# A causal mask carried by constant rows of the score operands instead of by mask products and selects, in a two-layer transformer block on one core

## The edit

Rows of the operands that the terms leave unused now hold constants. In layer 0 rows 96 and 97 are for the maximum and 26 rows from 98 on for the mask, one for each block of 5 positions of a tile; in layer 1 the maximum has rows 48 and 49, and 43 mask rows, for blocks of 3 positions, begin at row 85. In a mask row keys and queries hold powers of two: their product is -2^21 (layer 0) or -2^26 (layer 1) and beyond where the key is later than the query, and at most 2^-5 or 2^-24 in size elsewhere. The products on diagonal tiles read all 128 rows; the product with `maskb` is gone, and for the second row tile the 256 columns of keys become two products of 128, of which only the diagonal one reads the mask rows. Layer 1's `E` products read the mask rows on the diagonal too, so that `clear` is left out in layer 1 and the product with the values waits for ScalarE; layer 0 keeps `clear`. The maximum is two rows of each head instead of 16 with selectors, written over zeros that a transfer places beforehand. Layer 1's terms are stacked by one transfer for all 16 heads, not one for each half. The filler products go from 57 and 46 to 55 and 17, and the written orders of all engines are changed (not shown).

```diff
-MAXROW = (96, 80)
-ZEROROWS = slice(48, 80)
+MAXROW = (96, 48)
+MASKROW = (98, 85)
+BLOCK = (5, 3)
+STEP, LEAK = (26, 50), (5, 24)
+FIRST, EARLIER = (52, 50), (74, 76)
...
+    t = np.arange(T)
+    blk = [t % TILE // n for n in BLOCK]
+    pos = [t % TILE % n for n in BLOCK]
+    for layer in range(2):
+        keys = c[:, NC + 2 * layer * T:NC + (2 * layer + 1) * T]
+        queries = c[:, NC + (2 * layer + 1) * T:NC + (2 * layer + 2) * T]
+        keys[MAXROW[layer]:MAXROW[layer] + 2] = 1.0
+        for b in range(blk[layer].max() + 1):
+            row = MASKROW[layer] + b
+            keys[row] = np.where(blk[layer] == b, 2.0 ** (STEP[layer] * pos[layer] - FIRST[layer]), 0.0)
+            own = -2.0 ** (FIRST[layer] - LEAK[layer] - STEP[layer] * pos[layer])
+            queries[row] = np.where(blk[layer] == b, own, np.where(blk[layer] < b, -2.0 ** EARLIER[layer], 0.0))
...
-EARLY, LATE = 57, 46
+EARLY, LATE = 55, 17
...
-        "c": ("C", range(12), range(12)),
+        "c": ("C", range(12), ()),
...
-        "q": ("STACK", (0, 2), (0, 2)),
-        "k": ("STACK", (1, 3), (1, 3)),
+        "q": ("STACK", (0, 2), (0,)),
+        "k": ("STACK", (1, 3), (1,)),
...
-                sp.wait_ge(sel_made, 1)
-                sp.dma_start(KS[0][1][96:112, :, :], KS[0][0][96:112, :, :]).then_inc(sel_in, 16)
-                for p in range(2):
-                    sp.dma_start(KS[1][p][80:96, :, :], KS[0][0][96:112, :, :]).then_inc(sel_in, 16)
-                sp.wait_ge(w_pool, 1)
-                for p in range(2):
-                    for tile_ in (QS[1][p], KS[1][p]):
-                        sp.dma_start(tile_[ZEROROWS, :, :], zrow[:, :].rearrange("p (a t) -> p a t", a=1)
-                                     .broadcast_to([32, NH, T])).then_inc(sel_in, 16)
+            def constant_rows(layer, p, o):
+                r = MAXROW[layer] + 2 * o
+                tiles = (KS, QS)[o]
+                if layer == 0:
+                    src = tiles[0][0][r:128, :, :]
+                else:
+                    sp.wait_ge(rows_made, 1)
+                    src = rows_c[r:128, o:o + 1, :].broadcast_to([128 - r, NH, T])
+                sp.dma_start(tiles[layer][p][r:128, :, :], src).then_inc(rows_set[layer][p], 16)
...
 
                 half, o = k // 2, k % 2
+                heads = slice(0, NH) if it.layer else slice(8 * half, 8 * half + 8)
                 if it.before(2).real and it.before(2).layer == it.layer:
-                    ready(sp, "E", it.before(2), 6 * half + 5)
+                    ready(sp, "E", it.before(2), 11 if it.layer else 6 * half + 5)
                 dst = (QS, KS)[o][it.layer][it.par]
                 done = stacked[half][it.par]
+                row = MAXROW[it.layer]
+                if it.n == 0 and k == 0:
+                    sp.wait_ge(w_pool, 3)
+                if o == 0:
+                    zeros = zrow[:, :].rearrange("p (a t) -> p a t", a=1).broadcast_to([2, heads.stop - heads.start, T])
+                    sp.dma_start(dst[row:row + 2, heads, :], zeros).then_inc(done, 16)
                 if it.layer == 0:
                     if o == 0:
                         gone(sp, "W", it, half)
                     else:
                         sp.wait_ge(k_low, 2 * it.m + half + 1)
                     for r, term in enumerate(TERMS[0]):
-                        sp.dma_start(dst[L * r:L * r + L, 8 * half:8 * half + 8, :],
+                        sp.dma_start(dst[L * r:L * r + L, heads, :],
                                      parts[:, it.par, 2 * o + term[o], 512 * half:512 * half + 512]).then_inc(done, 16)
                 else:
                     sp.wait_ge(split_l, 2 * it.m + o + 1)
                     for r, term in enumerate(TERMS[1]):
-                        sp.dma_start(dst[HD * r:HD * r + HD, 8 * half:8 * half + 8, :],
-                                     parts1[64 * half:64 * half + 64, it.par, o, term[o], :]).then_inc(done, 16)
+                        sp.dma_start(dst[HD * r:HD * r + HD, heads, :], parts1[:, it.par, o, term[o], :]).then_inc(done, 16)
+                if it.n == 0 and k == 3:
+                    constant_rows(0, 1, 0)
+                    constant_rows(0, 1, 1)
+                elif 1 <= it.n < 5 and k == 3:
+                    constant_rows(1, (it.n - 1) // 2, (it.n - 1) % 2)
 
             def max_rows(it, half):
                 gone(sp, "MT", it, half)
                 row = MAXROW[it.layer]
-                dst = QS[it.layer][it.par][row:row + MAXROWS, 8 * half:8 * half + 8, :]
-                sp.dma_start(dst, mT[:, it.par, half:half + 1, :].broadcast_to([MAXROWS, 8, T]))\
-                    .then_inc(max_in[half][it.par], 16)
+                dst = QS[it.layer][it.par][row:row + 2, 8 * half:8 * half + 8, :]
+                sp.dma_start(dst, mT[:, it.par, half:half + 1, :]).then_inc(max_in[half][it.par], 16)
...
-                mm(ps[:, OB, :], identb[:, :], maskb[:, :, :].rearrange("p h t -> p (h t)"), start=True, stop=True)
+                mm(ps[:, OB, :].rearrange("p (a t) -> p a t", a=4), identb[:, :],
+                   identb[:, :].rearrange("p (a t) -> p a t", a=1).broadcast_to([128, 4, 128]), start=True, stop=True)
...
             def scores_for_max(it, k):
                 u, r = k // 3, k % 3
-                rows = MAXROW[it.layer]
-                if k in (0, 6):
+                rows = MASKROW[it.layer]
+                if k == 0 or k == 6 and it.layer == 0:
                     pe.wait_ge(stacked[k // 6][it.par], stacked_count(it))
-                if it.n == 0 and k == 0:
-                    pe.wait_ge(w_pool, 4)
-                elif it.n == NB and k == 0:
-                    pe.wait_ge(sel_in, 16 * 7)
+                if it.m < 2 and k == 0:
+                    if it.n == 0:
+                        pe.wait_ge(w_pool, 3)
+                    pe.wait_ge(rows_set[it.layer][it.par], 32 if it.n else 1)
                 free("M", it, k)
                 dst = ps[:, S1[k % 2], :]
                 if r == 0:
                     for j in range(4):
-                        mm(dst[:, j * TILE:(j + 1) * TILE], head(QS, it, 4 * u + j, rows, slice(0, TILE)),
-                           head(KS, it, 4 * u + j, rows, slice(0, TILE)), start=(j == 0), stop=False)
-                    last = mm(dst, identb[:, :], maskb[:, :, :].rearrange("p h t -> p (h t)"), start=False, stop=True)
-                else:
+                        last = mm(dst[:, j * TILE:(j + 1) * TILE], head(QS, it, 4 * u + j, 128, slice(0, TILE)),
+                                  head(KS, it, 4 * u + j, 128, slice(0, TILE)), start=True, stop=True)
+                else:
                     for j in range(2):
                         h = 4 * u + 2 * (r - 1) + j
-                        mm(dst[:, j * T:(j + 1) * T], head(QS, it, h, rows, slice(TILE, T)),
-                           head(KS, it, h, rows, slice(0, T)), start=(j == 0), stop=False)
-                    last = mm(dst.rearrange("p (h t) -> p h t", h=2)[:, :, TILE:T], identb[:, :], maskb[:, 0:2, :],
-                              start=False, stop=True)
+                        mm(dst[:, j * T:j * T + TILE], head(QS, it, h, rows, slice(TILE, T)),
+                           head(KS, it, h, rows, slice(0, TILE)), start=True, stop=True)
+                        last = mm(dst[:, j * T + TILE:(j + 1) * T], head(QS, it, h, 128, slice(TILE, T)),
+                                  head(KS, it, h, 128, slice(TILE, T)), start=True, stop=True)
                 last.then_inc(full[S1[k % 2]], 1)
 
             def transpose_max(it, half):
@@ -977,31 +1013,39 @@
 
             def scores_for_exp(it, k):
                 u, r = k // 3, k % 3
-                rows = MAXROW[it.layer] + MAXROWS
+                rows = MASKROW[it.layer]
+                masked = 128 if it.layer else rows
                 if k in (0, 6):
                     pe.wait_ge(max_in[k // 6][it.par], 16 * it.half + 16)
-                    if it.n == 0:
-                        pe.wait_ge(sel_made, 1)
-                    elif it.n == 1:
-                        pe.wait_ge(sel_in, 16 * 7)
                 free("E", it, k)
                 b = S2[k % 2]
                 if r < 2:
                     for j in range(2):
                         h = 4 * u + 2 * r + j
-                        last = mm(ps[:, b, j * T:(j + 1) * T], head(KS, it, h, rows, slice(0, TILE)),
-                                  head(QS, it, h, rows, slice(0, T)), start=True, stop=True)
+                        if it.layer == 0:
+                            last = mm(ps[:, b, j * T:(j + 1) * T], head(KS, it, h, rows, slice(0, TILE)),
+                                      head(QS, it, h, rows, slice(0, T)), start=True, stop=True)
+                            continue
+                        mm(ps[:, b, j * T:j * T + TILE], head(KS, it, h, 128, slice(0, TILE)),
+                           head(QS, it, h, 128, slice(0, TILE)), start=True, stop=True)
```

(103 more changed lines are left out.)

14 lines of the change are left out of this document (3 added, 11 removed).

## The program it belongs to

```python
# layer 0, latent 32 per head
att = jnp.einsum('bhql,bhkl->bhqk', q_for_k, k_lat) * L ** (-0.5)
causal = jnp.tril(jnp.ones((T, T), dtype=bool))
att = jnp.where(causal[None, None], att, -jnp.inf)
att = jax.nn.softmax(att, axis=-1)
y_lat = jnp.einsum('bhqk,bhkl->bhql', att, v_lat)
...
# layer 1, head size 8
scores = jnp.einsum('bhqd,bhkd->bhqk', q, k) / math.sqrt(hd)
scores = jnp.where(causal[None, None], scores, jnp.asarray(-10000.0, scores.dtype))
probs = jax.nn.softmax(scores, axis=-1)
ctx = jnp.einsum('bhqk,bhkd->bhqd', probs, v)
...
x = _layernorm(x + _L0_attn_ref(...), axis=-1)
x = _layernorm(x + _L0_ffn_ref(...), axis=-1)
x = _layernorm(x + _L1_attn_ref(...), axis=-1)
x = _layernorm(x + _L1_ffn_ref(...), axis=-1)
```

## Baseline

| | before |
|---|---|
| time, median of 3 (range) | 460.22 us (458.68 to 460.5) |
| the profiled execution: its time, its span | 463.39 us, 461.8 us |
| mean granted TensorE clock | 0.979 |
| busy: PE, PEld, DVE, ACT, POOL | 92%, 63%, 66%, 59%, 46% |
| chain that ended last, by engine | PE 52%, DVE 7%, SPq 6%, ACT 4%, issue 3%, DMA 2%, POOL 1% |
| PE matmuls, mean traffic | 3688, 68 GB/s |

### Its profile

The page is one execution under the profiler, slowest core; times in us unless marked ns, Lnnn a source line. Parts: engine busy times, 40 slices in busy tenths (PEclk is TensorE's granted clock), DMA queues, the critical chain, the costliest instruction groups (busy, mean ns, idle before and its releaser), DMA issues.

```text
span 461.8 us, 10543 instructions
## 1 busy us (share of the span) xinstructions
PE 423.5 (92%) x3688; PEld 291.9 (63%) x3688; DVE 303.6 (66%) x824; ACT 274.7 (59%) x599; POOL 213.1 (46%) x359
## 2 busy tenths in 40 slices
PE   3989999989999999999989899999999989999884
PEld 3546655656675765755756576676777767677552
DVE  3477766685768687865785868856676646675221
ACT  4534367825857557478185455846768656667622
POOL 1724245814746546455263242553647434545420
PEclk9989999979999999999999999999999979999998
DMA  5956442404512517125056222222322222221000
GB/s 157 158 108 89 87 97 65 109 2 71 99 32 61 107 39 136 44 51 89 16 111 98 57 60 57 53 61 61 83 60 57 69 66 48 51 52 34 13 13 12
DMA packets 52473, 31.60 MB, mean 68 GB/s; under 512 B 6539, under 2 KB 52118, under 8 KB 52374
## 3 DMA queue, kind: packets, MB, share of 16 engines
q1 hardware_dynamic: 52134, 30.93, 32.5%
q10 hardware_dynamic: 288, 0.01, 0.0%
HBM read 6.40 MB, written 2.10 MB: 18 GB/s over the span
## 4 chain that ended last, share of the span: by engine, by line
PE 52%; DVE 7%; SPq 6%; ACT 4%; issue 3%; DMA 2%; POOL 1%; ACTq 0%; POOLq 0%; DVEq 0%
SPq L515 6%; PE ps L1012 5%; PE ps L1089 5%; PE ps L992 4%; PE ps L963 4%; PE ps L1099 3%; PE ps L901 3%; PE ps L1095 2%; PE ps L997 2%; PE ps L1015 2%; PE ps L957 2%; DVE nm L1300 2%; PE ps L965 2%; PE ps L959 2%; DMA QS<-mT 2%
## 5 line engine op out<-in xcount | busy, mean ns | idle before, releaser
L738 ACT ACTIVATE prob<-ps 128x512 f32<-128x512 f32 x192 | 107.9, 595 | 33.8 <-PE ps L992 25.1
L603 POOL TENSOR_SCALAR_AFFINE_SELECT prob<-prob 128x256 f32<-128x256 f32 (+1 forms) x192 | 90.9, 489 | 68.8 <-ACT prob L738 67.0
L1300 DVE TENSOR_REDUCE nm<-ps 128x2 f32<-128x512 f32 x128 | 85.8, 685 | 28.6 <-PE ps L965 27.9
L963 PE MATMUL ps<-KS,QS 96*128 96x256 bf16 (+1 forms) x256 | 49.6, 277 | 4.4 <-DVE nm L1300 1.6
L992 PE MATMUL ps<-QS,KS 112*128 112x256 bf16 (+1 forms) x256 | 46.4, 278 | 4.8 <-DMA QS<-mT 2.3
L608 POOL TENSOR_TENSOR rstd<-ve,neghalf 128x2 f32<-128x2 f32 x32 | 23.1, 723 | 59.0 <-DVE nmean L1318 59.0
L1296 DVE TENSOR_REDUCE nm<-ps 128x4 f32<-128x512 f32 x64 | 43.8, 684 | 7.1 <-PE ps L959 6.3
L1012 PE MATMUL ps<-prob,vaug 128*32 128x256 f32 x512 | 41.3, 390 | 0.6 <-POOL prob L603 0.5
L965 PE MATMUL ps<-maskb,identb 128*128 128x256 bf16 x128 | 35.4, 277 | 0.0
L590 POOL TENSOR_TENSOR ks<-tb,cst 128x512 f32<-128x512 f32 x16 | 20.3, 1270 | 32.3 <-ACT tb L694 32.2
L901 PE MATMUL ps<-xT,WL 128*128 128x256 f32 x128 | 33.7, 387 | 0.7 <-DVE kc L1266 0.3
(11 more groups left out here) (210 smaller groups left out, 884.6 us busy)
## 6 DMA issues: line engine op xcount, KB each, us to landing
KS<-parts SPq DMA_DIRECT2D x48, 128.0 KB
QS<-parts SPq DMA_DIRECT2D x48, 128.0 KB
QS<-parts SPq DMA_DIRECT2D x96, 32.0 KB
KS<-parts SPq DMA_DIRECT2D x96, 32.0 KB
QS<-mT SPq DMA_DIRECT2D x32, 64.0 KB, 2.5
xin<-x SPq DMA_DIRECT2D x8, 128.0 KB, 2.7
xf<-x SPq DMA_DIRECT2D x8, 128.0 KB, 3.1
x_scratch<-xo SPq DMA_DIRECT2D x8, 128.0 KB, 2.5
```

The lines of the kernel that those rows point to most:

```text
L603: g.affine_select(out=v, in_=v, compare_op=ALU.is_ge, fill=0.0, base=0, pattern=[[0, heads], [1, TILE]], channel_multiplier=-1).then_inc(c ...
L738: a_.activation(prob[:, (12 * it.n + k) % NP, :], ps[:, S2[k % 2], :], ACT.Exp).then_inc(taken[S2[k % 2]], 1)
L963: mm(dst[:, j * T:(j + 1) * T], head(QS, it, h, rows, slice(TILE, T)), head(KS, it, h, rows, slice(0, T)), start=(j == 0), stop=False)
L1300: v.tensor_reduce(nm[:, it.par, 1, h:h + 2], ps[:, b, :].rearrange("p (h t) -> p h t", h=2), AX.X, ALU.max, negate=True).then_inc(taken[b], 1)
```

## Expected

The prediction took TensorE, busy 92% of the span, to set the pace in attention of both layers. Its terms, 16 + 8 + 1 + 1 - 1 = 25 us, led from 460.2 to 435 us, range 425 to 447.

## Measured

New time over old: 1.056, so slower.

| | before | changed |
|---|---|---|
| time, median (range) | 460.36 us (458.68 to 464.65) | 487.44 us (485.45 to 496.48) |
| ratio to before | | 1.056, 95% interval 1.046 to 1.066 |
| span of the profiled execution, mean granted clock | 461.8 us, 0.979 | 483.7 us, 0.951 |
| PE busy, matmuls | 423.5 us (92%), 3688 | 408.0 us (84%), 3849 |

What follows compares the result with a forecast made beforehand.

Steps and rivals of the forecast that it cites:

- halved issues free SyncE and TensorE: Layer 1's stacks: issues fall from 192 to 96 and 8 for zeros; 14 us freed on SyncE, 8 us counted.
- mask streaming: Attention of both layers: removing mask products frees TensorE 28 us of streaming, 18 on the path, 16 net of extra loads.
- the constants of layer 1: Early in the kernel: constant rows and zeros add issues, which was counted as 1 us lost.
- the clock, with waits for the maximum rows: TensorE, less busy, gets its low clock more often and waits for maximum rows: 464 us; slower by over 0.5% given 0.04.

## Review

### Why the prediction was wrong

**The main cause.** In layer 1 TensorE waits for transfers to land. The merged transfers of its stacks carry 64 KB each in the issue time of 32 KB, and they aren't delivered at that rate. In the changed kernel twelve were issued in 7.9 us of SyncE's time, the last landed 6.9 us after its issue, and 15.7 us went by from the release of a buffer to its first use. As one release and one count now cover all 16 heads, the first score product of a sequence waits for the landing of all of it. From 300 to 430 us TensorE waited 22.0 us for stacks and maximum rows, 2.3 us before; from the last expert sum of layer 0 to the end the kernel took 176.6 us, 156.5 before. With the same issues at the same places moving half the bytes it took 459.8 us instead of 487.4, waited 3.5 us and needed 146.5 us for layer 1; with half of the transfers left out it took 453.1 us. So the bytes of these transfers, at this pace and behind a single count, hold 28 us of the changed kernel's time.

That this is about the size of the loss doesn't make it the whole of the loss. The kernel before moved the same number of bytes, in twice as many transfers, and these runs move half as many. With the mask rows in the orders of the kernel before and the stacks by halves, so with no merged transfer at all, the kernel took 475.8 us, 15 us over the kernel before. What part of the 27 us has that second source is open.

**The step that failed: halved issues free SyncE and TensorE, 8 us gained.** SyncE's issues did halve. But the prediction priced a stack by its issues alone. That was right while 32 KB went out every 0.65 us (about 50 GB/s asked for): each was moved in 0.3 to 0.35 us, before the next was issued. It took the same for 64 KB (100 GB/s asked for): the first took the whole 0.65 us, and with several under way the trace shows 50 to 80 GB/s and a queue that outlasts the issues by 6 us. Instead of 8 us gained, 28 us hang on these bytes, though in the new orders of jobs stacks by halves were dearer still (504.5 us). The wait from issue to landing had no term in the sum; the profile's page gave no landing time for these transfers, and their rate was not worked out.

**What else stood in that queue.** Transfers issued behind the terms came late too. The load of `xf`, a tile with the input of one sequence, 128 KB both times, took 6.5 us to land beside the 64 KB transfers and 2.5 us beside the 32 KB ones; the maximum rows, 8 KB, were used 5.3 us after their issue. Carrying fewer maximum rows (2 for 16) did not help them. The 64 KB transfers aren't their only trouble: with stacks by halves in the orders of the kernel before, TensorE waited 11.4 us for maximum rows, as in the changed kernel (11.1). Why is open.

**The step that held, nearly: mask streaming.** The prediction took 28 us of streaming by starts, of which 18 lay on the path by the chain, less 2 for the added weight loads, 16 net. (It counted 256 added products; the score products for the exponential in layer 1 add another 128, and the instruction count agrees: 256 + 128 - 192 mask products - 31 fillers is the 161 by which 3849 exceeds 3688.) Products of the size of the removed ones, put back into the changed kernel, cost 12.7 us. The share of the chain was a fair guide to what the removal is worth, and the busy time of the removed groups (60 us) was not.

**What the sum left out.** Without the term for the issues the sum stood at 443 us; with the stacks' delay taken away the kernel reached 460 (half the bytes) and 453 us (half of the transfers). In layer 0 half of the mask streaming went. Put back, it moved the last expert sum by 6.7 us, though an unchanged layer 0 came as late in another run at a lower clock. Yet layer 0 ended 2 us later than before, so by these figures some 8 us are lost there to the rest of the change. One place where the trace shows time lost is early: from the first expert product of the first sequence to that of the second are 40.7 us (97.3 to 138.0) instead of 26.9 (102.1 to 129.0), while the constants of layer 1, two transfers of 640 and two of 624 KB between 72.6 and 148.3 us, share the queue. That is seen from 60 to 100 us (slices of 1 us, two of these transfers issued at 72.6 and 95.4 us):

```profile
DMA  0000000040699999999995104354003126999999
GB/s 0 8 8 0 0 0 0 0 122 17 239 152 132 138 135 142 197 195 199 224 152 72 23 8 139 131 162 117 0 0 103 36 83 179 165 141 136 126 125 164
```

The prediction gave them 1 us. They don't make this step long by themselves: in the orders of the kernel before, with the same four transfers at about the same times (62.0 to 157.0 us), it takes 27.6 us (103.3 to 130.9). So the long step comes with the new orders. But there too layer 0 ends late, 6 us after the kernel before (311.4 against 305.3 us), and what costs these us was not tried and stays open.

**The rivals.** The prediction named the clock, with waits for the maximum rows, as the strongest way to a slower kernel, 464 us. Both came: TensorE's waits for these rows rose from 2.3 to 11.1 us (300 to 430 us), and the granted clock did fall, 0.979 to 0.951; with two levels, 1.2 and 2.4 GHz, this is 47 us at the lower one instead of 19. What that costs can be estimated from executions of one kernel: of the kernel before, 456.8 us at 0.990 and 460.7 at 0.982; with half of the transfers, 450.2 at 0.978 and 455.7 at 0.956. That is 0.3 to 0.5 us for each us more at the lower level, so some 8 to 15 us for these 28, an estimate. This overlaps with the waits: in layer 1 the clock was 0.87 from 300 to 340 us, a stretch in which TensorE was busy 31.6 of 40 us and stood for transfers, and with half of the transfers, and the same products, it was 1.00 in that stretch and 0.974 in the mean. But waits are not all of it: with mask rows in the old orders and halves it was 0.87 from 180 to 220 us with TensorE busy 37.9 of 40 us, and 0.948 in the mean. The clock was not varied alone, so it is a possible part cause of the 15 us of that run and of the loss, argued and not shown. The orders alone don't explain the loss: in the old orders the same merged transfers took 528.2 us against 475.8 with halves. Nor is going back to halves the cure in the new orders: placed behind one another they took 504.5 us, since the maximum rows then stood behind up to 24 issues in SyncE's order.

### What to carry to other kernels

Price a transfer by issue and by rate: the time in which one of them is moved, scaled to the new size, against the interval between issues. Here 32 KB took 0.3 to 0.35 us of 0.65, so 64 KB would leave nothing over; the rate under a full queue (50 to 80 GB/s) was lower still than that of one transfer (100), and only a trace with such a queue showed it. Merging transfers pays while the issues are the limit; past it the queue grows behind the issuing engine, and everything issued later, small loads too, lands late. A merged transfer also merges the release and the first use, so read the time from the last reader of a buffer to its next first reader, not the issue time.

### What the runs showed of the hardware

- Back-to-back transfers whose destination is 8 partitions of 16 heads in rows of 512 bytes, from 128 partitions, were served mostly at 50 to 80 GB/s, with the DMA share at about 0.6 and never full for long. The first of a row of them moved its 64 KB in about 0.65 us, 100 GB/s. In layer 0 the same queue, with terms of 32 partitions and constants of 78 and 80, reached 125 to 224 GB/s at shares of 0.9 and more (the stretch from 60 to 100 us shown above). So the limit was not the sum of the 16 engines. The Trainium skill, "DMA: Bandwidth & Descriptors", section "Why a DMA increments its semaphore by 16 and not by 1", says that a transfer is split over the largest number of engines up to 16 that divides the slowest dimension of both sides; with 8 destination partitions that is 8, with 32 it is 16. The trace agrees in part: while single 32 KB transfers to 8 partitions ran in the kernel before, the share rose to about 0.5 (385 to 387 us); but with the 64 KB ones queued its mean was 0.62 (380.3 to 382.3 us, stacks and 8 KB of maximum rows), more than 8 of 16 engines would give if the share counts each engine once. No run here varied the number of engines alone.
- By the Trainium skill, "DMA: Bandwidth & Descriptors", section "Queues, rings and completion order", descriptors on one engine are consumed in ring order. The load of `xf`, late by 4 us behind 64 KB transfers and not behind 32 KB ones, agrees.
- Two bf16 products of 128 columns cost TensorE no more than one of 256: in the timeline of the changed kernel the two halves of a split product start 0.06 us apart (365.61 and 365.67 us), four in 0.24 us, where two of 256 columns before took 0.22.
